# Weight copies shared by three engines, x products moved between steps, absolute sums moved by a step, and a scaling written as a product of two tensors

### What is the reference?

```python
def cell(h, x):
    gi = x @ W_ih + b_ih
    gh = h @ W_hh + b_hh
    i_r, i_z, i_n = jnp.split(gi, 3, axis=-1)
    h_r, h_z, h_n = jnp.split(gh, 3, axis=-1)
    r = jax.nn.sigmoid(i_r + h_r)
    z = jax.nn.sigmoid(i_z + h_z)
    n = jnp.tanh(i_n + r * h_n)
    h_new = (1.0 - z) * n + z * h
...
def _ternary_quant(w):
    s = jnp.mean(jnp.abs(w))
    wq = jnp.round(jnp.tanh(w / (s + EPS))) * jnp.arctanh(s)
...
swish = jax.nn.silu(_linear_bit(x, w1, g1))
x_v = _linear_bit(x, w2, g2)
h = swish * x_v
return _linear_bit(h, w3, g3)
```

### What does the change do?

Four things are edited. The bfloat16 copy of block k = 2 of W_hh is cut in two halves, one made by ScalarE and one by GpSimd after the transpose for step 3; ScalarE's copy of block 1 is cut in two, the first half ahead of the tanh of step 2. TensorE's halves of x products are laid out anew over steps 5, 6 and 7 (1, 2, 2 where there were 2, 2, 1), and the two small products for the weight's maximum come after the x products of step 5. The absolute sums of the second and third matrix are dealt out anew: pieces 3s and 3s+1 to ScalarE and 3s+2 to VectorE, s steps after the first. GpSimd's scaling of the candidate's x part takes the scalar as a repeated tensor.

```diff
-        X_JOBS = {BLIND: [(6, 0)], BLIND + 1: [(6, 1), (7, 0)], BLIND + 2: [(7, 1), (8, 0)],
-                  BLIND + 3: [(8, 1), (9, 0)], BLIND + 4: [(9, 1)]}
+        X_JOBS = {BLIND: [(6, 0)], BLIND + 1: [(6, 1), (7, 0)], BLIND + 2: [(7, 1)],
+                  BLIND + 3: [(8, 0), (8, 1)], BLIND + 4: [(9, 0), (9, 1)]}
...
 def act_abs(i, since):
-            return [m for m in (3 * since - 2, 3 * since - 1) if 0 <= m < PIECES]
+            return [m for m in (3 * since, 3 * since + 1) if m < PIECES]
 def dve_abs(i, since):
-            return [m for m in (3 * since,) if m < PIECES]
+            return [m for m in (3 * since + 2,) if m < PIECES]
...
 @block.gpsimd
-            def round_roughly(k):
+            def round_roughly(k, j):
                 pool.wait_ge(whh_in[k], 16)
-                pool.tensor_copy(whh_rough[:, k, :, :], whh_raw[:, k, :, :]).then_inc(rough_done, 1)
+                pool.tensor_copy(whh_rough[:, k, j, :], whh_raw[:, k, j, :]).then_inc(rough_done, 1)
...
-                pool.tensor_scalar(gates[:, s, quarter(XN)], gates[:, s, quarter(XN)], C, None, ALU.mult)\
+                pool.tensor_tensor(gates[:, s, quarter(XN)], gates[:, s, quarter(XN)], C.broadcast_to([P, P]), ALU.mult)\
                     .then_inc(xn_scaled, 1)
...
-            round_roughly(0)
+            round_roughly(0, slice(0, KC))
...
                 if t + 1 == BLIND:
                     round_gates(BLIND)
-                    round_roughly(2)
+                    pool.wait_ge(change_done, 1)
+                    round_roughly(2, slice(KC // 2, KC))
...
 @block.tensor
-                    pe.wait_ge(rough_done, KC + 1)
+                    pe.wait_ge(rough_done, KC + 3)
...
-                if t == BOUND:
-                    to_row(rowm[:, KC:KC + 1], max_done, 2)
...
-                for n, job in enumerate(X_JOBS.get(t, [])):
+                for job in X_JOBS.get(t, []):
                     x_matmuls(*job)
-                    if t == BOUND and n == 0:
-                        everywhere(P + 1, 2)
+                if t == BOUND:
+                    to_row(rowm[:, KC:KC + 1], max_done, 2)
+                    everywhere(P + 1, 2)
...
 @block.scalar
+            def round_roughly(k, j):
+                act.wait_ge(whh_in[k], 16)
+                act.activation(whh_rough[:, k, j, :], whh_raw[:, k, j, :], ACT.Identity).then_inc(rough_done, 1)
...
                 act.activation(keep_new[:, :], update, ACT.Identity, scale=neg_h, bias=H_SCALE).then_inc(keep_done, 1)
+                if mode == "blind" and t == BLIND - 1:
+                    round_roughly(1, slice(0, KC // 2))
                 act.wait_ge(inner_done, t + 1)
...
                 if t == BLIND - 1:
-                    act.wait_ge(whh_in[1], 16)
-                    act.activation(whh_rough[:, 1, :, :], whh_raw[:, 1, :, :], ACT.Identity).then_inc(rough_done, 1)
+                    round_roughly(1, slice(KC // 2, KC))
+                    round_roughly(2, slice(0, KC // 2))
```

### Where does the old version spend its time?

How to read it: one execution, slowest core, us unless ns; L and a number is a source line. 1 busy time by engine, 2 the same in 40 slices (tenths; PEclk the granted TensorE clock), 3 DMA queues, 4 the chain that set the end, 5 groups by cost and what they waited for, 6 DMA issues and landing times.

```text
span 239.7 us, 8062 instructions; the slowest of 8 cores (237.6 to 239.7 us)
## 1 busy us (share of the span) xinstructions
PE 178.0 (74%) x3238; PEld 115.5 (48%) x3238; DVE 171.6 (72%) x483; ACT 144.3 (60%) x374; POOL 113.6 (47%) x237
## 2 busy tenths in 40 slices
PE   7999978948697778776877777875555426985990
PEld 2433334415476667665766666754443312442450
DVE  1027788788968987988778898776557775689941
ACT  2002767677647886777567877726566674568710
POOL 2022733545636635555555555536778433475100
PEclk9999999985569999999999999979795985799797
DMA  5999999930000555500044555000000000000011
GB/s 116 284 327 331 268 295 272 168 134 3 0 3 3 180 176 178 175 10 1 5 152 118 187 170 176 4 3 15 15 14 9 19 14 13 0 1 3 0 44 53
DMA packets 9223, 23.59 MB, mean 98 GB/s; under 512 B 1100, under 2 KB 3028, under 8 KB 9052
## 3 DMA queue, kind: packets, MB, share of 16 engines
q1 hardware_dynamic: 9120, 23.00, 32.4%
q10 hardware_dynamic: 60, 0.03, 0.0%
HBM read 21.98 MB, written 0.52 MB: 94 GB/s over the span
## 4 chain that ended last, share of the span: by engine, by line
PE 27%; DVE 25%; POOL 21%; issue 16%; ACT 8%; POOLq 1%; DVEq 0%; ACTq 0%
PE banks L687 6%; DVE change_flat L1113 5%; POOL room_a L474 5%; POOL share_old L464 5%; PE banks L768 4%; POOL states L484 4%; PE banks L724 4%; PE banks L745 4%; PE banks L641 3%; DVE share_new L1096 3%; DVE whh_lo L1165 2%; DVE change_hi L1117 2%; DVE banks L1088 2%; ACT banks L901 2%; PE banks L670 2%
## 5 line engine op out<-in xcount | busy, mean ns | idle before, releaser
L687 PE MATMUL banks<-whh_hi,change_hi 128*32 128x256 f16 x640 | 27.1, 294 | 36.8 <-DVE change_hi L1117 36.7
L484 POOL TENSOR_TENSOR states<-share_new,share_old 128x128 f32<-128x128 f32 x50 | 22.8, 456 | 39.5 <-DVE change_flat L1113 38.4
L687 PEld LDWEIGHTS banks<-whh_hi,change_hi 128*32 128x32 f16 x640 | 14.1, 100 | 46.1 <-DVE change_hi L1117 43.4
L893 ACT ACTIVATE reset<-banks 128x128 f32<-128x128 f32 x47 | 13.0, 277 | 37.3 <-PE banks L687 37.2
L464 POOL TENSOR_TENSOR share_old<-update,states 128x128 f32<-128x128 f32 x45 | 21.0, 466 | 24.8 <-ACT update L895 24.5
L1004 ACT ACTIVATE raw<-raw,at 128x512 f32<-128x512 f32 x48 | 31.7, 711 | 0.0
L641 PE MATMUL banks<-stage 128*32 128x384 f32 x320 | 28.1, 488 | 0.0
L670 PE MATMUL banks<-gates,identf 128*128 128x256 f32 x60 | 22.8, 465 | 0.0
L1178 DVE TENSOR_SCALAR stage<-raw 128x512 bf16<-128x512 f32 x48 | 22.6, 470 | 0.0
L898 ACT ACTIVATE keep_new<-update,sc 128x128 f32<-128x128 f32 x50 | 20.1, 402 | 1.8
L997 ACT ACTIVATE scr<-raw 128x512 f32<-128x512 f32 x34 | 20.9, 620 | 0.0
(11 more groups left out here) (174 smaller groups left out, 394.2 us busy)
## 6 DMA issues: line engine op xcount, KB each, us to landing
raw<-w SPq DMA_DIRECT2D x24, 512.0 KB, 4.1
stage<-w_ih SPq DMA_DIRECT2D x4, 768.0 KB, 11.5
stage<-w_hh SPq DMA_DIRECT2D x3, 768.0 KB, 17.3
gains<-g SPq DMA_DIRECT2D x1, 1024.0 KB, 24.5
stage<-w_hh SPq DMA_DIRECT2D x2, 384.0 KB, 20.0
stage<-x_t SPq DMA_DIRECT2D x1, 640.0 KB, 6.3
gains<-g SPq DMA_DIRECT2D x2, 256.0 KB, 22.2
stage<-x_res SPq DMA_DIRECT2D x1, 512.0 KB, 6.4
```

The lines of the kernel that those rows point to most:

```text
L484: pool.tensor_tensor(states[:, place(t), :], share_new[:, t % 2, :], share_old[:, :], ALU.add)\
L687: last = pe.matmul(all_sums(t)[tile(j), HN:UPDATE, :], state[:, tile(k)], w[:, k, j, 0:2 * P], start=False, stop=False, skip_group_check=True)
```

### How fast was the old version?

| | before |
|---|---|
| time, median of 3 runs | 242.41 us (242.13 to 242.65) |
| profiled execution | 241.79 us |
| its span, slowest core | 239.7 us |
| TensorE matmul busy | 178.0 us, 74% |
| VectorE busy | 171.6 us, 72% |
| ScalarE busy | 144.3 us, 60% |
| GpSimd busy | 113.6 us, 47% |
| mean granted TensorE clock, slowest core | 0.902 |
| chain that ended last | TensorE 27%, VectorE 25%, GpSimd 21%, issue 16%, ScalarE 8% |

### What was expected?

The 50 GRU steps were taken as one dependent chain, about 3 us a step, changed only where an engine arrives late. Terms 0.6 + 0.8 + 0.95 - 1.9 = 0.45 us saved gave 241.9 us, range 240.6 to 243.2 us.

### What happened to the run time?

Run time went down by 1.0%.

| | before | after |
|---|---|---|
| time, median of 8 runs each | 241.89 us | 239.28 us |
| ratio of the times | | 0.990, 95% interval 0.987 to 0.993 |
| span of the slowest core, profiled | 239.7 us | 237.4 us |
| spans of the eight cores | 237.6 to 239.7 us | 234.7 to 237.4 us |
| TensorE matmul busy | 178.0 us | 179.2 us |

The account below looks back on a forecast made before the run.

Parts of the forecast that it names:

- Copies of the weights: Steps 2 to 3: halving GpSimd's cast and holding it until the transpose frees about 1.2 us; 0.6 us counted as saved.
- The half copy set ahead of ScalarE's tanh: Step 2, ScalarE: the half copy ahead of the tanh was to cost 0.1 us.
- The casts side by side: Step 3: VectorE's casts (1.24 us) and GpSimd's half cast (about 0.73 us) may exclude each other, losing most of the gain.
- Step 5: TensorE starts step 6's products near 41.7, not 43.01; VectorE's work limits the candidate's gain to about 0.8 us.
- the longer step 7: Step 7, TensorE: the added x work hides behind VectorE's three splits.
- Steps 20 and 34: ScalarE gets two absolute sums, 0.81 us each, against 0.67 us of slack: 0.95 us lost per step, 1.9 us in all.
- Steps 25 to 28 and 39 to 41: Steps 25 and 39 lose VectorE's reduction; TensorE's 0.66 us wait at step 40 and 0.3 us at 26 go: 0.95 us back.
- The product of two tensors on GpSimd: GpSimd's scaling falls from about 0.9 us to 0.46 us, ten times, off the chain.
- The prediction's case for a slower kernel: Whole kernel: casts exclude each other, scales eat most of step 5, ScalarE costs 1.9 us: 243.0 us; slower had chance 0.32.

### Why was the prediction wrong?

It said 241.9 us in a range from 240.6 to 243.2 us, and 239.28 us was measured. The main cause of the measured gain is step 5. There TensorE had 32 matmuls of x by W_ih, and a wait of 0.86 us for a row of maxima, between the products of step 5 and those of step 6, which started 1.8 us after their input was ready. With 16 of the matmuls in later steps and the small products at the end, the step that follows takes 3.35 us and not 4.73 us and the one behind it 3.46 us and not 3.63 us: 1.53 us less from the transpose for step 3 to that for step 9 on every core when only this was changed in the kernel before, and 1.4 to 1.6 us more time when only this was put back in the changed kernel (1.7 us by the ratios to the kernel before in the two groups of runs).

The distances below are between the starts of the transposes that hand TensorE its input; for each part the kernel before was run with that part alone.

- Copies of the weights, one GpSimd cast halved and held back until the transpose: forecast 0.6 us. VectorE's share_new, slowed beside that cast, did come back to 0.29 us from 1.54 us, 1.25 us less. The half copy set ahead of ScalarE's tanh, forecast to cost 0.1 us, cost nothing: it ran from 26.84 to 27.67 us and the tanh's input was ready at 27.65 us. The casts side by side cost 0.38 us where most of the gain was expected to go. 0.87 us in all; changed alone, the median core's span fell by 0.83 us. The mechanism was right, the loss too large.
- Step 5: forecast 0.8 us, measured 1.53 us. The step that failed is "VectorE still does the scales and the addition of x, so the candidate of step 6 comes only about 0.8 us earlier". The forecast took the end of VectorE's addition of x, at 43.00 us, for the limit, and that limit alone leaves 0.99 us and not 0.8 us: before the change the candidate started only at 43.99 us, as it waited 0.99 us more for ScalarE's reset gate, which was late behind TensorE's products; that wait went whole. Nor did VectorE's scales (the small instructions that make scales of the weights' maximum) stay where they were: they wait for TensorE's small product, which now came earlier, and start 0.23 us after the transpose for step 6 where they started 0.49 us after it. So the candidate starts 1.69 us after that transpose where it started 3.06 us after it, 1.37 us less, and the step behind gave 0.17 us more. With the matmuls laid out anew and the small products left ahead of them, the wait for the reset gate went but the scales stayed late, and the gain was 1.09 us. The earlier row of maxima cost the chain nothing, the distance from the transpose for step 5 to that for step 6 being 3.90 us with and without the change. That the longer step 7 hides behind VectorE's splits of the weights was right: the distance from the transpose for step 8 to that for step 9 took 4.62 us before and 4.63 us with this part alone; the other 0.03 us of the 4.66 us after come with GpSimd's product of two tensors, which alone gives 4.66 us.
- Steps 20 and 34, in which ScalarE got two absolute sums beside two weight tanhs: forecast a loss of 1.9 us, measured 0.46 us (0.20 and 0.26 us). This is the largest miss, and the one that turned a clear gain into almost none. Two mistakes. An absolute sum was counted at 0.81 us, its activation of 0.62 us and the read of its accumulator of 0.19 us (both in the trace), but the next activation starts 0.62 us after the one before, so two take 1.23 us and not 1.62 us; less 0.67 us of slack that is a reset about 0.5 us late, not 0.95 us. And a late reset is not a late chain: its sigmoid and the next then followed each other at 0.15 us and not 0.22 us, and GpSimd's subtraction two links on fell from 0.70 to 0.52 us; before, VectorE's rounding of a weight piece ran beside it from its start, after, that had begun 0.20 us before it, which may be the reason but was not tested.
- Steps 25 to 28 and 39 to 41, which lose VectorE's reduction and TensorE's wait: forecast 0.95 us back, measured 0.31 us and 0.36 us. The part at TensorE was over-sized: in step 40 TensorE's wait of 0.66 us went and the chain gained 0.26 us, so the wait stood mostly beside it. Besides, one core of the kernel before, the slowest, lost 1.57 us in step 41 at half clock, and no core after.
- The product of two tensors on GpSimd: forecast off the chain and so it was, but for 0.03 us in each of about four steps. Alone it took 242.34 us against 242.02 us before, within the noise (ratio 0.998 to 1.003).

The sum with measured sizes is 0.87 + 1.53 + 0.31 + 0.36 - 0.46 - 0.1 (0.03 us in each of about four steps for the product of tensors) = 2.5 us, against 2.6 us measured. That they are so close is in part luck. The prediction had no term for what lies behind the steps, and there the mean of the cores took 0.45 us more (44.83 to 45.28 us); with only the absolute sums dealt anew it took 0.66 us more and the time stayed where it was. From the transpose for step 9 to that for step 14, where the granted clock is 0.5 for a third to four fifths of the stretch, the mean took 0.23 us more, but it took 0.48 us more in the kernel with only the sums dealt anew, which does not differ from the kernel before up to step 20, so this is how executions differ and not the change. The mean of the eight spans fell by 1.95 us, and the spans of the median core for the four parts alone add up to 2.0 us; the slowest core, which sets the time, gained more (2.3 us in the profiled executions), as in the profiled execution before it was the one with 1.57 us lost in step 41. What decides on which work the low clock falls was not settled.

The prediction's case for a slower kernel, 243.0 us, rested on the same 1.9 us of ScalarE, on casts that exclude each other over their whole length, and on scales that eat most of step 5; none of the three came in that size.

On the casts the Trainium skill, page "SBUF — State Buffer", section "SBUF: two separate sides", says that GpSimd and VectorE, the latter in an instruction with two inputs in SBUF among others, share a pair of ports which one of them holds for a whole instruction while the other waits. The trace before agrees: share_new, a product of two tensors in SBUF, started 0.06 us behind GpSimd's cast of 1.47 us and lasted 1.54 us. In the kernel after, VectorE's first cast took 0.52 us and its second, started 0.30 us after GpSimd's, 1.18 us; GpSimd's took 1.07 us. By the page's rule, and with half of 1.47 us for GpSimd's half cast, the three would last 1.24 + 0.73 = 1.97 us (an estimate); 1.62 us was measured, so the loss was smaller than this estimate. It does not show that the casts overlapped: GpSimd's ended 0.69 us after VectorE's first and VectorE's second 0.41 us after GpSimd's, which would fit casts that take turns, too.

### What carries over to other kernels?

Work that is off the chain but stands between two of its links on an in-order engine costs as much as it makes the second link late, and it should be moved to a step where another engine is later still: 16 matmuls taken out of step 5 gave 1.1 us, and put into step 7 they cost 0.01 us, as VectorE's weight splits ended later anyhow. When one link is made earlier, look in the trace for how long the next one waited for it: that wait, 0.99 us here, is the gain to count on. Price a queue of like instructions by the distance of their starts, not by the sum of their parts, and follow a late link to the join at which the chain takes it up. Parts of 0.3 to 0.8 us can't be told from noise by the time of the slowest of eight cores; the distances between one instruction's starts in every step can, where they are equal to 0.01 us from core to core. They say nothing of what is lost behind the last step, as the absolute sums show.

### What did the runs show of the hardware?

The granted clock of TensorE, 0.5 of full speed (1.2 GHz) in some stretches and 1.0 (2.4 GHz) in others, is not the same on the cores of one run, and one step took 1.57 us more on a core where it fell. In the profiled execution before, in step 40 behind the wait for the absolute sum, core 6 and core 0 ran the same instructions; first core 6, then core 0:

```profile
158.14 0.38 PE L636 MATMUL banks<-asum,kconst 128*128 128x1 f32 x2 [0.66 <-DVE asum L1188]
158.45 1.05 PE L687 MATMUL banks<-whh_lo,change_hi 128*32 128x256 f16 x16
159.28 0.65 PE L679 MATMUL banks<-whh_lo,change_hi 128*32 128x128 f16 x16
```

```profile
158.44 0.62 PE L687 MATMUL banks<-whh_lo,change_hi 128*32 128x256 f16 x16
158.89 0.40 PE L679 MATMUL banks<-whh_lo,change_hi 128*32 128x128 f16 x16
```

From 158 to 163 us the mean granted clock was 0.66 on core 6 and 1.00 on core 0. Core 6 took 4.69 us from the transpose for step 41 to that for step 42 and was the slowest core; core 0 took 3.13 us. Over the profiled executions of the five kernels that deal the absolute sums to the steps as the kernel before does, 7 of 40 cores had such a step, and of the three that deal them as the kernel after does 0 of 24; on the seven, and on no other core, the granted clock fell to 0.5 between the transposes for steps 40 and 42. The count points to TensorE's wait of 0.66 us in step 40 as what brings the low clock there, but the deal of the sums moves work of VectorE and ScalarE as well, and no run took away the wait alone.

Whether a core that escapes the low clock in one part meets it in the next stays open. In the kernel before, the three cores whose distance from the transpose for step 47 to that for step 48 was 3.08 us needed 45.23 to 45.34 us from the last transpose to the end, and the five with 3.40 to 3.71 us needed 44.36 to 44.79 us. In the kernel with only the X_JOBS lines changed, three cores with 3.08 us needed 44.11 to 44.83 us and the others 43.97 to 44.55 us, so it is no rule.
